# One semaphore for each half of the staging tile, for the accumulating stores of a fused attention and FFN layer

## What was changed

The accumulating stores get two semaphores, `dya` for half 0 and `dyb` for half 1 of `ostage`. Before a store is issued, GpSimd waits for the last accumulating store of the same half only, and VectorE waits for the same before it copies into that half. `FFN_pass1` waits on `dya` for half 0 and on `dyb` for half 1. A function that nothing calls, `OutProjPart`, is deleted.

```diff
-        for name in [..., "dtr", "t", "v", "s"]:
+        for name in [..., "dtr", "dyb", "t", "v", "s"]:
...
-        dtr = sems["dtr"]
+        dtr, dyb = sems["dtr"], sems["dyb"]
+        DYA = [dya, dyb]
...
-            "dyp_last": 0, "dya_last": 0,
+            "dyp_last": 0, "dya_last_p": [0, 0],
...
             dyp.wait(VE, stx["ost_rp"][1])
-            dya.wait(VE, stx["ost_ra"][1])
+            dyb.wait(VE, stx["ost_ra"][1])
...
-        def OutProjPart(b, g, tt):
...
                 dyp.wait(VE, stx["ost_rp"][p])
-                dya.wait(VE, stx["ost_ra"][p])
+                DYA[p].wait(VE, stx["ost_ra"][p])
                 cp_s = vS.inc(VE.tensor_copy(ostage[:, p * 1024:(p + 1) * 1024], Pp))
                 stx["sfree_v"][p] = cp_s
                 vS.wait(GE, cp_s)
-                dya.wait(GE, stx["dya_last"])
-                stx["dya_last"] = dya.inc(GE.dma_start(y_d[b, tt * 128:(tt + 1) * 128, :],
-                                                       ostage[:, p * 1024:(p + 1) * 1024],
-                                                       accum_op=OP.add), 16)
-                stx["ost_ra"][p] = stx["dya_last"]
+                DYA[p].wait(GE, stx["dya_last_p"][p])
+                stx["dya_last_p"][p] = DYA[p].inc(GE.dma_start(y_d[b, tt * 128:(tt + 1) * 128, :],
+                                                               ostage[:, p * 1024:(p + 1) * 1024],
+                                                               accum_op=OP.add), 16)
+                stx["ost_ra"][p] = stx["dya_last_p"][p]
...
         dyp.wait(SY)
         dya.wait(SY)
+        dyb.wait(SY)
```

More of the change, by code:

```diff
@@ L170, in build @@
         sems = {}
-        for name in ["dwp", "dxp", "dws", "dyt", "dx", "dx2", "dyp", "dya", "dbo", "dbi", "dtr", "t", "v", "s"]:
+        for name in ["dwp", "dxp", "dws", "dyt", "dx", "dx2", "dyp", "dya", "dbo", "dbi", "dtr", "dyb", "t", "v", "s"]:
             sems[name] = Sem(st, nc, "sem_" + name)
```

## What the kernel has to compute

```python
def reference(x, W1_q, W2_q, W1_k, W2_k, W_v, b_v, W_out, b_out, G1_R, G2_R, G1_I, G2_I, ...):
    xn = layernorm(x)
    # attention, 16 heads of 64; q and k are 6 wide
    L_q = exterior(xn @ W1_q.T, xn @ W2_q.T)      # six 2x2 minors per head, normalised
    L_k = exterior(xn @ W1_k.T, xn @ W2_k.T)
    scores = einsum('bqhc,bkhc->bhqk', L_q, L_k @ J6.T) * 6 ** -0.5     # causal
    v = xn @ W_v.T + b_v
    attn = softmax(scores) @ v
    attn = attn @ W_out.T + b_out
    # ffn: a complex linear map, W_real and W_imag unfolded from G1 and G2
    ffn = concat([xr @ W_real.T - xi @ W_imag.T, xr @ W_imag.T + xi @ W_real.T]) + biases
    return x + attn + ffn
```

## The kernel as it stood

| | us |
|---|---|
| median of 3 runs | 4751.27 (4743.28 to 4759.63) |
| the profiled execution, its time | 4752.29 |
| its span, the slowest core | 4751.2 |
| spans of the 8 cores | 4695.8 to 4751.2 |
| TensorE matmul busy | 2862.2 (60%) |
| VectorE busy | 1384.9 (29%) |
| ScalarE busy | 1474.8 (31%) |
| matmuls of the burst (line 509), busy | 256.9 |
| copies of the burst (line 518), busy | 78.3 |
| share of the stores to y in the chain that ended last | 7% |
| mean granted clock of TensorE, slowest core | 0.651 |

### One profiled run, no edit

The page is one execution under the profiler, slowest core; times in us unless marked ns, Lnnn a source line. Parts: engine busy times, 40 slices in busy tenths (PEclk is TensorE's granted clock), DMA queues, the critical chain, the costliest instruction groups (busy, mean ns, idle before and its releaser), DMA issues.

```text
span 4751.2 us, 36014 instructions; the slowest of 8 cores (4695.8 to 4751.2 us)
## 1 busy us (share of the span) xinstructions
PE 2862.2 (60%) x10528; PEld 989.5 (21%) x10528; DVE 1384.9 (29%) x2833; ACT 1474.8 (31%) x1729; POOL 139.7 (3%) x210
## 2 busy tenths in 40 slices
PE   2358555566656855566655864556665586666665
PEld 1115111122112411112211421111221151111112
DVE  4533433322222333332222323332222231111111
ACT  0000144443331034443333004443342203455450
POOL 1200000000000000000000010000000000000001
PEclk9867665567656955557666875556775695555558
DMA  5501301111100311011200041001110022000004
GB/s 110 46 0 57 99 27 28 33 58 63 49 7 9 54 38 34 27 38 62 67 27 11 5 73 34 27 27 56 63 58 7 5 45 36 14 12 12 13 12 73
DMA packets 87144, 180.26 MB, mean 38 GB/s; under 512 B 41760, under 2 KB 42920, under 8 KB 86960
## 3 DMA queue, kind: packets, MB, share of 16 engines
q0 software_dynamic: 56672, 75.38, 8.4%
q1 hardware_dynamic: 30288, 102.58, 7.4%
HBM read 114.36 MB, written 69.73 MB: 39 GB/s over the span
## 4 chain that ended last, share of the span: by engine, by line
PE 45%; DMA 21%; DVE 14%; ACT 12%; issue 8%; DVEq 0%; SPq 0%; ACTq 0%; POOLq 0%; POOL 0%
PE O L603 18%; DMA cdiv<-rscr 10%; DMA y<-ost 7%; PE S L563 7%; PE F L404 5%; ACT exps L586 5%; PE F L440 4%; DMA rscr<-cdiv 3%; DVE oT L645 3%; ACT cdiv L629 3%; ACT cdiv L627 3%; PE F L447 3%; PE F L330 2%; DVE exps L594 1%; PE F L310 1%
## 5 line engine op out<-in xcount | busy, mean ns | idle before, releaser
L586 ACT ACTIVATE exps<-S 128x1024 bf16<-128x1024 f32 (+3 forms) x1280 | 1120.1, 894 | 2103.7 <-PE O L603 1354.5
L603 PE MATMUL O<-exps,vaug 128*65 128x512 bf16 (+3 forms) x2560 | 1038.2, 507 | 842.4 <-DVE oT L645 500.3
L563 PE MATMUL S<-fqp,fkp 6*128 6x512 bf16 (+3 forms) x2560 | 617.2, 491 | 431.3 <-ACT exps L586 424.9
L603 PEld LDWEIGHTS O<-exps,vaug 128*65 128x65 bf16 x2560 | 230.8, 136 | 1283.8 <-issue 1264.7
L645 DVE TENSOR_TENSOR oT<-O,cdiv 64x512 bf16<-64x512 f32 x256 | 174.9, 683 | 923.5 <-DMA cdiv<-rscr 917.7
L563 PEld LDWEIGHTS S<-fqp,fkp 6*128 6x128 bf16 x2560 | 141.1, 97 | 1146.4 <-issue 1140.1
L594 DVE TENSOR_TENSOR exps<-exps,tri 128x256 bf16<-128x256 bf16 x512 | 142.9, 290 | 736.1 <-ACT exps L586 733.3
L509 PE MATMUL S<-wout,oT 128*128 128x512 bf16 x1024 | 256.9, 412 | 93.9 <-DVE ost L518 83.6
L404 PE MATMUL F<-wv,xnT 128*128 128x256 bf16 x2048 | 252.5, 284 | 0.6 <-DVE vaug L416 0.3
L310 PE MATMUL F<-idt,xnst 128*128 128x128 f32 x512 | 121.5, 417 | 149.7 <-DVE xnst L297 149.7
L404 PEld LDWEIGHTS F<-wv,xnT 128*128 128x128 bf16 x2048 | 195.2, 101 | 63.0 <-issue 25.1
(11 more groups left out here) (75 smaller groups left out, 1959.2 us busy)
## 6 DMA issues: line engine op xcount, KB each, us to landing
y<-ost POOLq DMA_DIRECT2D x128, 512.0 KB, 5.2
x2st<-x SPq DMA_DIRECT2D x64, 512.0 KB, 4.2
cdiv<-rscr SPq DMA_DIRECT2D x128, 256.0 KB, 3.7
xst<-x SPq DMA_DIRECT2D x56, 512.0 KB, 4.5
exps<-x SPq DMA_DIRECT2D x8, 512.0 KB, 3.9
wv<-wvT POOLq DMA_DIRECT2D x8, 256.0 KB, 23.0
wout<-woutT POOLq DMA_DIRECT2D x8, 256.0 KB, 23.9
tascr<-qk POOLq DMA_DIRECT2D x16, 128.0 KB, 2.0
```

The costliest lines, as they stand in the source:

```text
L563: tS.inc(TE.matmul(S_ps[:, ss * 1024 + j * 512 + soff: ss * 1024 + j * 512 + 512], fk_pad[32 * m4:32 * m4 + 6, kt * 128:kt * 128 + 128], f ...
L586: sS.inc(SE.activation(e_out, e_in, AF.Exp))
L603: ins = TE.matmul(O4[:, j * 512 + off:(j + 1) * 512], vaug[:, kt * 1040 + h * 65: kt * 1040 + h * 65 + 65], exp_sb[:, ss * 1024 + j * 512 ...
```

## Measured

Run time went down by 2.5%.

| | us |
|---|---|
| median after, 10 runs | 4620.98 (4606.54 to 4649.99) |
| median before, 10 runs | 4741.32 (4734.71 to 4759.63) |
| ratio after to before | 0.9748, 95% interval 0.9721 to 0.9775 |
| spans of the two profiled executions, slowest core | 4751.2 before, 4626.4 after |

The kernel became 2.5% faster, and nearly all of it lies in the four bursts of the output projection. From the start of the first copy to that of the last they took 87.8, 87.8, 85.6 and 85.6 us before, 346.8 us together, and 57.2, 58.0, 55.3 and 57.3 us after, 227.8 us together: 119.0 us less. Outside them the slowest core needed 4751.2 - 346.8 = 4404.4 us before and 4626.4 - 227.8 = 4398.6 us after, so 5.8 of the 124.8 us between the two executions lie outside. A tile here is a fifteenth of that time: 346.8 / 60 = 5.78 us before and 227.8 / 60 = 3.80 us after.

The account below looks back on a forecast made before the run. Each output-projection burst was bound by serial stores, 5.8 us a tile; two in flight, lengthened to 6.5 us, plus hand-overs give 4.2 us. Saved (5.8 - 4.2) x 15 x 4 = 96 us; 4751 - 96 = 4655 us, range 4625 to 4712.

Parts of the forecast that it names:

- The serial store as the limit of before: Output-projection burst before the change: accumulating stores of 5.2 to 5.8 us, one at a time with 0.49 us issue gaps, set its end.
- The burst as fully exposed time: Output-projection burst closing each of four batches: nothing else runs there and queued work is drained before it, so savings count fully.
- The new tile time: Output-projection burst after the change: 4.2 us per tile instead of 5.8, over 15 tiles in four bursts, saving 96 us.
- the ring of one half of the staging tile: Output-projection burst: copy 1.23, issue 0.5 and store 5.4 us, together 7.1 us for two tiles, 3.6 us per tile.
- The longer store: Output-projection burst with two stores in flight: a store lengthens from 5.4 to 6.5 us, giving 4.1 us per tile.
- allowance of 0.1 us a tile for hand-overs: Output-projection burst after the change: hand-overs raise the tile from 4.1 to 4.2 us.
- the starting point: Whole kernel before the change: 4751 us, from which the saving of 96 us was subtracted.
- a DMA share of three quarters: DMA engines in the denser output-projection burst: at this share a store was allowed to lengthen to 6.5 us.
- The way to a slower time: Denser output-projection burst: TensorE's clock falls to 0.56, sixteen matmuls take 6.4 us, kernel near 4787 us; slower given 0.03.

## Afterwards

### Why the prediction was right in its direction and too small in its size

**Main cause, shown.** At the end of each batch, in a burst, 16 tiles are projected and added to y by stores of 5.4 us, and the kernel before had one of them in flight at a time. The change allows two, one for each half of the staging tile. The time from first to last copy fell by 119.0 us over the four bursts, and the median by 4741.32 - 4620.98 = 120.3 us. With the two semaphores kept but the stores put one after the other again, the kernel took 4724.52 us against 4724.14 us of the kernel before on the same chip.

**The serial store as the limit of before: right.** The prediction had 5.8 us a tile, a store and its issue. Measured, over the 15 tiles from first to last copy in each of four bursts, were 346.8 / 60 = 5.78 us, and leaving out half of the matmuls of each tile left it at 345.0 / 60 = 5.75 us. A store with its issue is a little longer than this tile, because only 14 stores lie between the first copy and the last: in the burst near 1600 us they took (1669.76 + 6.58 - 1590.44) / 14 = 6.1 us each.

**The burst as fully exposed time: right.** What the bursts lost, the kernel lost. The stretches outside them changed by 5.8 us of 4404.

**The new tile time: the step that failed.** The prediction put it at 4.2 us. It took the ring of one half of the staging tile (copy, issue, store, and again), which carries two tiles with the other half's, and let the store in it lengthen from 5.4 to 6.5 us because another is in flight. The ring was right: with half of the matmuls left out the bursts stayed at 224.9 us in all (227.8 us with all of them), and with a third staging buffer they fell to 207.2 us. The longer store was the error. The median store in a burst took 5.3 to 5.5 us before and 5.3 to 5.7 us after, in the mean 0.1 us more and not 1.1 us. In two later runs, both on one chip, the four medians were 5.1 to 5.2 us with the stores put back one after the other, and 5.4 to 5.9 us with two in flight and half of the matmuls: 0.4 us more in the mean. The tile took 227.8 / 60 = 3.80 us. The prediction had worked out 3.6 us without any lengthening, and its allowance of 0.1 us a tile for hand-overs was about right: the 8.17 us of one turn of the ring near 1605 us hold 1.24 us of copy, 0.49 us of issue, 6.25 us of store and 0.19 us between them.

In time, the prediction had (5.8 - 4.2) x 60 = 96 us and the bursts gave 119 us. Measured were 4621 us, 34 us below the 4655 us predicted and 4 us below the lower end of the range, 4625 us. (4.2 - 3.80) x 60 = 24 us of that come from the longer store, and 10 us from the starting point: the prediction subtracted from 4751 us, the median of three runs, and ten runs gave 4741.32 us. From 4741 us it would have ended at 4645 us, so the step that failed is the larger part.

**Why so little disturbance.** The prediction took a DMA share of three quarters as a sign that the stores would slow each other. The share (the DMA packets' time over the time of 16 engines) was in fact 0.83 to 0.93 in the bursts after. But a store does not need the engines all of its time. In the store that the kernel before issued at 1634.21 us they moved nothing for the first 1.4 us, were busy for 3.6 us at a share of 0.94, and the store landed 0.3 us later; between its last data and the first of the next store they stood idle for at least 2.2 us. Over whole bursts the packets took 0.57 x 5.85 = 3.3 us a tile before and 0.88 x 3.80 = 3.3 us after, where the prediction had 3.0 us. So in a ring of 7.6 us two stores need some 6.7 us of the engines, an estimate from these shares, and fit. That the second store runs mainly in the idle time of the first is argued from these numbers; no run moved one against the other. Only with three buffers and half of the matmuls, at 3.04 us a tile, did the median store reach 6.9 to 7.6 us in every burst. The Trainium skill, "DMA: Bandwidth & Descriptors", section "Anatomy of one DMA — SWDGE (gpsimd) path", gives each DMA a constant part of about 2.0 us, most of it the confirmation of the last write, and 436 GB/s beyond it. By that, as an estimate, 512 KB take 3.2 us. The accumulating stores of this kernel took 5.4 us alone, so the size does not fit them. In the store above 1.7 us stood outside its packets, near the page's constant part, but 1.4 us of them lay before the first packet and only 0.3 us behind the end of the last, as the profile has it.

**The way to a slower time: it did not happen.** The prediction feared that the denser burst would drop TensorE to half clock, 6.4 us a tile. The opposite came: granted clock 0.89 to 0.93 in the bursts before, 1.00 after. Before, TensorE waited 83.6 us for copies in 42 gaps, most of them of some 2 us and the longest of 3.7 us, and after some of them it ran at 1.2 GHz, with one weight load every 0.43 us. One such place in the kernel before is near 1624 us, where the granted clock was 0.50 from 1623.35 to 1628.60 us:

```profile
1623.35 5.28 PE L509 MATMUL S<-wout,oT 128*128 128x512 bf16 x12 [3.69 <-DVE ost L518]
...
1624.15 0.15 PEld L509 LDWEIGHTS S<-wout,oT 128*128 128x128 bf16 x1 [0.28 <-issue]
1624.58 0.15 PEld L509 LDWEIGHTS S<-wout,oT 128*128 128x128 bf16 x1 [0.28 <-issue]
```

After the change TensorE's gaps within a burst were of at most 1.1 us, and it stayed at 2.4 GHz. The Trainium skill, "TensorE: Matmul & The Clock Gate", section "What's actually happening", says that the throttled state is the default and that activity releases it; these traces agree, and by it the fear had the wrong sign. For the time it made no difference that could be seen: with half of the matmuls left out of the kernel before, the bursts took 345.0 us at a granted clock of 0.64 to 0.67, against 346.8 us.

### What to carry to other kernels

When a chain reads store, short gap, store, and the DMA share is only some half in that time, a second store in flight can pay: here the tile fell from 5.78 us, set by stores one after the other, to 3.80 us. Work out three times per tile: the ring of one buffer (copy, issue, store) divided by the number of buffers, the matmuls, and the packets of the DMA engines. Take the largest. Here these were (1.2 + 0.5 + 5.4) / 2 = 3.6 us, 3.45 us and some 3.3 us, and the tile took 3.80 us: some 0.1 us for hand-overs and 0.1 us for stores longer than 5.4 us came on top of the ring. The third of them is not a floor, since with three buffers and half of the matmuls a tile took 3.04 us, but near it the stores lengthened. Give each buffer in flight a semaphore of its own: the Trainium skill, "DMA: Bandwidth & Descriptors", section "Why a DMA increments its semaphore by 16 and not by 1", says that with a shared one the count can be reached by increments of the later transfer; no run here tried that.

### What was unexpected

A DMA share of 0.91 to 0.96 in the bursts with three staging buffers was not a limit: they ran at TensorE's own pace, 3.45 us a tile, with 143 to 144 GB/s. With half of the matmuls besides, the tile fell to 3.04 us and the rate rose to 153 to 164 GB/s, while the share rose only to 0.96 to 0.98. In stretches of 10 us within the bursts the column even read up to 1.06 in both kernels, so it is not a strict share of time. A share near 1 told poorly how much room was left. The length of the single store told more: its medians were 5.2 to 5.9 us in the first of the two and 6.9 to 7.6 us in the second.

The third staging buffer, which takes no further memory, brought the kernel from 0.9748 to 0.9689 of the time before. The intervals (0.9721 to 0.9775 and 0.9653 to 0.9724) just touch, but the bursts are 227.8 - 207.2 = 20.6 us shorter in the traces.
